# Grouped attention of a four-layer kernel: 128-column matmuls cut into column tiles of 32

### Which function is being tuned?

```python
def _L2_xattn_ref(hidden_states, encoder_hidden_states, Wq, Wk, Wv, Wo, q_norm_w, k_norm_w):
    ...
    q = (hidden_states @ Wq).reshape(B, S, N_HEADS, HEAD_DIM)
    k = (encoder_hidden_states @ Wk).reshape(B, S_enc, N_KV_HEADS, HEAD_DIM)
    v = (encoder_hidden_states @ Wv).reshape(B, S_enc, N_KV_HEADS, HEAD_DIM)
    q = rms_norm(q, q_norm_w)
    k = rms_norm(k, k_norm_w)
    ...
    scores = jnp.einsum('bqhd,bkhd->bhqk', q, k) * scale
    probs = jax.nn.softmax(scores, axis=-1)
    out = jnp.einsum('bhqk,bkhd->bqhd', probs, v)
    out = out.reshape(B, S, N_HEADS * HEAD_DIM)
    return out @ Wo
```

### Which lines change?

The matmuls of the projections, the scores, the values products and the output are each replaced by up to four, one for every 32 columns of the stationary operand (`stripes(m)` gives the slices; 82 columns make three, 100 or 128 make four). Each writes its own 32 PSUM partitions, with the same moving operand. The transposes (`turn` and `transpose`) stay as they were, over the whole array.

```diff
-        def products(out, m, t, kv, b):
+        def products(bank, m, t, kv, b):
             for c in range(DC):
                 for j, (x, y) in enumerate(PARTS):
-                    last = nc.tensor.matmul(out, k.context.parts[:, b, x, c, MOFF[t]:MOFF[t] + m], gw.Wkv[:, kv, y, c, :],
-                                            start=(c == 0 and j == 0), stop=(c == DC - 1 and j == 2))
+                    for at in stripes(m):
+                        last = nc.tensor.matmul(k.psum[at, bank, :], k.context.parts[:, b, x, c, MOFF[t] + at.start:MOFF[t] + at.stop],
+                                                gw.Wkv[:, kv, y, c, :], start=(c == 0 and j == 0), stop=(c == DC - 1 and j == 2))
             return last
...
                 for c in range(DC):
-                    last = nc.tensor.matmul(k.psum[0:m, bank, :], k.XT[:, c, b * S:(b + 1) * S],
-                                            gw.Wq[:, c, q * KVW:(q + 1) * KVW], start=(c == 0), stop=(c == DC - 1))
+                    for at in stripes(m):
+                        last = nc.tensor.matmul(k.psum[at, bank, :], k.XT[:, c, b * S + at.start:b * S + at.stop],
+                                                gw.Wq[:, c, q * KVW:(q + 1) * KVW], start=(c == 0), stop=(c == DC - 1))
...
                 for j, (q, key) in enumerate(PARTS):
-                    last = nc.tensor.matmul(k.psum[0:S, SC + g, 0:n], QT[:, q, h, :],
-                                            KT[:, key, h // GRP, g * BANK:g * BANK + n], start=(j == 0), stop=(j == 2))
+                    for at in stripes(S):
+                        last = nc.tensor.matmul(k.psum[at, SC + g, 0:n], QT[:, q, h, at],
+                                                KT[:, key, h // GRP, g * BANK:g * BANK + n], start=(j == 0), stop=(j == 2))
...
                 for j, (v, x) in enumerate(PARTS):
-                    last = nc.tensor.matmul(k.psum[:, OUT, 0:2 * S], V[0:MSZ[t], v, t, g * HD2:(g + 1) * HD2],
-                                            pt[0:MSZ[t], p % 2, x, t, :, :].rearrange("p h n -> p (h n)"),
-                                            start=(t == 0 and j == 0), stop=(t == MT - 1 and j == 2))
+                    for at in stripes(HD2):
+                        last = nc.tensor.matmul(k.psum[at, OUT, 0:2 * S], V[0:MSZ[t], v, t, g * HD2 + at.start:g * HD2 + at.stop],
+                                                pt[0:MSZ[t], p % 2, x, t, :, :].rearrange("p h n -> p (h n)"),
+                                                start=(t == 0 and j == 0), stop=(t == MT - 1 and j == 2))
...
             for n in range(2):
-                last = nc.tensor.matmul(k.psum[0:S, Y, n * D:(n + 1) * D], ot[:, p % 2, n * S:(n + 1) * S],
-                                        gw.Wo[:, 2 * p + n, :], start=True, stop=True, skip_group_check=True)
+                for at in stripes(S):
+                    last = nc.tensor.matmul(k.psum[at, Y, n * D:(n + 1) * D], ot[:, p % 2, n * S + at.start:n * S + at.stop],
+                                            gw.Wo[:, 2 * p + n, :], start=True, stop=True, skip_group_check=True)
```

More of the change, by code:

```diff
@@ L1766, in project @@
             if j < MT:
-                last = products(k.psum[0:m, bank, :], m, j, 0, b)
+                last = products(bank, m, j, 0, b)
             else:
@@ L1789, in project_values @@
                 pe.wait_ge(v_ready, b * MT + t - 1)
-            products(k.psum[0:m, VB + t % 2, :], m, t, 1, b).then_inc(vp_done, 1)
+            products(VB + t % 2, m, t, 1, b).then_inc(vp_done, 1)
         def turn(j, b):
```

### What does the profiler show before the change?

One profiled execution on the slowest core, in us unless ns is written; L12 is line 12 of the kernel. 1 busy time (PEld: TensorE's weight loads), 2 busy tenths in 40 slices (PEclk: granted clock), 3 DMA queues, 4 the chain that ended last, 5 costly groups with the idle time before them and its releaser, 6 DMA issues.

```text
span 632.8 us, 16123 instructions; the slowest of 8 cores (625.9 to 632.8 us)
## 1 busy us (share of the span) xinstructions
PE 591.9 (94%) x6733; PEld 456.3 (72%) x6733; DVE 429.0 (68%) x1052; ACT 338.1 (53%) x727; POOL 82.5 (13%) x129
## 2 busy tenths in 40 slices
PE   7789899999999999999999999999999999999995
PEld 5356667778996899455577776645677789998594
DVE  5957888756436356797788886987788865344425
ACT  4758788783223123576666664865666642223321
POOL 2311411110320034000000000000000002761000
PEclk9989999999999999999999999999999999999999
DMA  8930000000469235300000000000000001557100
GB/s 244 298 103 3 4 5 4 5 5 1 157 208 329 65 100 184 117 0 1 1 1 2 0 1 1 2 1 0 1 2 1 1 1 51 168 183 238 39 1 13
DMA packets 17602, 40.24 MB, mean 64 GB/s; under 512 B 1938, under 2 KB 12054, under 8 KB 17274
## 3 DMA queue, kind: packets, MB, share of 16 engines
q1 hardware_dynamic: 17530, 39.22, 19.2%
HBM read 39.01 MB, written 0.20 MB: 62 GB/s over the span
## 4 chain that ended last, share of the span: by engine, by line
PE 69%; ACT 14%; DVE 12%; issue 3%; DMA 1%; SPq 0%; DVEq 0%; ACTq 0%
PE psum L1033 11%; ACT g_pr L1918 7%; PE psum L1755 7%; PE psum L1040 6%; PE psum L1816 6%; PE psum L657 5%; PE psum L640 5%; PE psum L605 4%; PE psum L1840 4%; PE psum L1826 3%; PE psum L1410 2%; PE psum L1774 2%; DVE g_mx L2009 2%; PE psum L1853 2%; PE psum L1431 2%
## 5 line engine op out<-in xcount | busy, mean ns | idle before, releaser
L1098 POOL TENSOR_TENSOR m_h<-m_hu,m_WB 128x200 f32<-128x200 f32 x56 | 37.0, 664 | 395.4 <-ACT m_WB L1086 352.2
L728 ACT ACTIVATE a_pr<-psum 128x800 f32<-128x800 f32 (+1 forms) x96 | 76.6, 832 | 19.3 <-PE psum L640 18.3
L1033 PE MATMUL psum<-XT,W 128*128 128x200 f32 x448 | 84.8, 334 | 0.0
L1816 PE MATMUL psum<-g_KT,g_QT 128*100 128x512 f16 (+1 forms) x288 | 67.8, 369 | 8.8 <-ACT g_pr L1918 8.2
L1033 PEld LDWEIGHTS psum<-XT,W 128*128 128x128 f32 x448 | 75.4, 190 | 0.1
L1929 ACT ACTIVATE g_pt<-psum 128x500 f16<-128x500 f32 (+1 forms) x96 | 44.4, 500 | 49.3 <-PE psum L1826 49.3
L1755 PE MATMUL psum<-g_Wkv,ctx_parts 128*128 128x512 f16 (+1 forms) x288 | 68.4, 379 | 0.0
L2021 DVE TENSOR_TENSOR g_pt<-psum,g_pt 128x500 f16<-128x500 f32 (+1 forms) x96 | 51.5, 566 | 22.8 <-ACT g_pt L1929 22.8
L1918 ACT ACTIVATE g_pr<-psum,g_nb,g_pos 100x512 f32<-100x512 f32 x64 | 60.5, 957 | 11.4 <-DVE g_nb L2014 11.4
L657 PE MATMUL psum<-a_pr,h_vs 128*9 128x100 f32 (+1 forms) x1536 | 56.6, 252 | 4.3 <-issue 4.3
L1816 PEld LDWEIGHTS psum<-g_KT,g_QT 128*100 128x100 f16 x288 | 32.8, 124 | 36.8 <-ACT g_pr L1918 18.8
(11 more groups left out here) (281 smaller groups left out, 968.0 us busy)
## 6 DMA issues: line engine op xcount, KB each, us to landing
W<-in_L_W SPq DMA_DIRECT2D x28, 768.0 KB, 4.6
c_values<-in_ctx SPq DMA_DIRECT2D x4, 1280.0 KB
g_Wq<-in_L_Wq SPq DMA_DIRECT2D x1, 2048.0 KB, 18.7
g_Wo<-in_L_Wo SPq DMA_DIRECT2D x1, 2048.0 KB, 23.0
h_ctxT<-in_ctxT SPq DMA_DIRECT2D x1, 1444.0 KB, 15.9
h_ctxT<-in_ctxT SPq DMA_DIRECT2D x1, 932.0 KB, 11.9
c_values<-in_ctx SPq DMA_DIRECT2D x8, 82.0 KB
h_Wkv<-in_L_WkvT SPq DMA_DIRECT2D x1, 512.0 KB, 7.2
```

Source lines behind the costliest of these rows:

```text
L728: nc.scalar.activation(pr[0:m, n % 2, r, :, :], k.psum[0:m, bank:bank + 2, 0:4 * S], ACT.Exp).then_inc(exp_done, 1)
L1033: last = nc.tensor.matmul(k.psum[:, at + c % BUF, 0:T], weights.gate_up(first + c, n, w), k.XT[:, w, :], start=(w == 0), stop=(w == DC - 1))
L1816: last = nc.tensor.matmul(k.psum[0:S, SC + g, 0:n], QT[:, q, h, :], KT[:, key, h // GRP, g * BANK:g * BANK + n], start=(j == 0), stop=(j = ...
```

### How long did it take before?

| what | before |
|---|---|
| median of 3 runs | 636.58 us (636.45 to 677.32) |
| profiled execution, its own time | 634.72 us |
| span of its slowest core | 632.8 us |
| spans of the 8 cores | 625.9 to 632.8 us |
| TensorE matmul busy | 591.9 us, 94% of the span, 6733 matmuls |
| VectorE, ScalarE, GpSimd busy | 429.0, 338.1, 82.5 us |
| granted TensorE clock, mean | 0.990 to 0.995 of full speed |

### What did the forecast say?

The prediction took TensorE to bound the grouped attention and priced 64 round trips between tiled and whole work at 28 us, less 6 us absorbed by idle time: 636.6 + 28 - 6 = 659 us, range 642 to 680 us.

### What happened to the run time?

Change in run time: +1.4%.

The kernel after the change takes 646.48 us (median of 4 runs, 645.65 to 665.17) against 637.32 us before (4 runs): a ratio of 1.0141, 95% interval 1.0116 to 1.0166, so 9.0 us more (7.4 to 10.6). That is slower, but by less than half of the 22 us forecast, and by less than 2%.

What follows compares the result with a forecast made beforehand.

Steps and rivals of the forecast that it cites:

- the 22 us forecast: Grouped stage: 28 us for round trips less 6 us absorbed, taking the kernel from 636.6 to 659 us.
- TensorE bounds the stage, so what is added to its order moves the end: Grouped attention: TensorE busy 33.32 of 34.00 us in projections, 84.84 of 90.00 in head steps; only small gaps absorb additions.
- Column tiles neither cost nor save streaming time: Grouped stage matmuls: four column tiles side by side take one whole matmul's time, 1.29 us for the same work either way.
- 64 changes of mode there and back: Grouped stage: 32 turned projection items and 32 heads, one round trip each at an estimated 0.44 us, 28 us together.
- The way into the whole array at 0.13 us: Before each transpose: 0.13 us lost, from first-layer tiled matmuls leaving the way free at 14.87 and transposes beginning at 15.00.
- The way back into tiles at 0.31 us: After each transpose: 0.31 us lost, from first-layer tiled work that could follow at 12.84 but begins at 13.15.
- The way to the other side that the prediction named as the strongest: Waits after transposes belong elsewhere; a mode change costs about 0.1 us, half absorbed: about 641 us; within 2% given 17%.
- Idle time that takes up some of it, 6 us: Head steps: about 3 of the idle 5 us per batch entry absorb some round-trip cost, 6 us in all.
- 80% for slower by over 2%: Whole kernel: chance given to slower by over 2%, beside 17% for within 2% and 3% for faster by over 2%.

### Why was the prediction wrong in size and right in kind?

**The main cause.** The change makes the kernel slower (646.48 against 637.32 us, ratio 1.0141) because TensorE now changes between column tiles and the whole array around every transpose, and each round trip costs it about a quarter of a microsecond: 1.99 us for a projection item instead of 1.73, and 10.51 us instead of 10.11 for a pair of heads, which has two round trips and hides part of one. Over 64 round trips the grouped attention took 12.0 us more (273.7 against 261.7 us). Experiments tell this from the number of pieces. With only the scores of the heads tiled the stage took 4.5 us more, and with only the middle one of their three PSUM banks tiled, a third of the pieces and the same 32 round trips, 4.4 us more. With one more round trip per head and fewer pieces than after the change it took another 4.2 us. With every matmul and every transpose of the stage tiled (the transposes made by ordinary matmuls) a projection item took 2.17 us against 2.19 us whole.

**TensorE bounds the stage, so what is added to its order moves the end: right in the main.** Nothing but TensorE's order changed, and the stage grew by 12.0 us. In the heads the bound is shared: of the 10.11 us of a pair the chain of waits spends 3.00 on ScalarE, between five transposes and the scores that wait for the exponentials.

**Column tiles neither cost nor save streaming time: right.** Nine whole score matmuls and 36 tiled ones both take 1.83 us, 18 whole values products and 72 tiled ones both 1.54 us. This was read from the first layer, and held even at 200 columns, where a tile has only 21 ns (1.54 us / 72). The Trainium skill's page "TensorE: Matmul & The Clock Gate", section "Measured speedup vs the span model", gives about 4 ns of overhead per further tile; in the steady streams of this chain none shows (1.54 us for 18 whole and for 72 tiled matmuls).

**64 changes of mode there and back: right.** 32 lie around the projected items and 32 in the head steps. With the projections alone tiled the stage took 7.4 us more, with the scores alone 4.5 us.

**The way into the whole array at 0.13 us: right.** After the change the transposes of a projection item start 1.41 us after the item's first matmul, before it 1.29: 0.12 us.

**The way back into tiles at 0.31 us: wrong, and this is the step that failed.** The prediction took it from one place in the first layer, where two whole transposes start at 12.62 us, tiled work "could follow at 12.84", and begins at 13.15. After the change the way back costs 0.14 us (0.58 us from the first transpose to the next tiled matmul, where it was 0.44). The tiled work at 13.15 had waited for something else, which the trace of before shows on VectorE and on the weight path:

```profile
12.40 0.69 DVE L781 COPY a_raw<-psum 128x512 f32<-128x512 f32 x1 [1.23 <-PE psum L605]
13.14 0.16 PEld L605 LDWEIGHTS psum<-h_Wkv,h_ctxT 128*32 128x32 f32 x8 [0.23 <-DVE a_raw L781]
```

The copy that frees that PSUM bank ends at 12.40 + 0.69 = 13.09 us, and the load follows at 13.14, put down to that copy. So some 0.17 of the 0.31 us belonged to the copy (an estimate, 0.31 - 0.14). TensorE's own row showed no idle time there, since the transposes' modelled ends covered it; the row of the weight loads did. With 0.26 us for a round trip in place of 0.44, the prediction's sum is 64 x 0.26 = 17 us, less its 6 us, or 11 us: 648 us, where 646.48 was measured. The way to the other side that the prediction named as the strongest, that these waits belong to something else, is what happened on the way back; its price of only 0.1 us a round trip is not. The measured time lies in the stated range of 642 to 680 us only because that range left much room below the sum.

**Idle time that takes up some of it, 6 us: about right.** At 0.26 us each the 64 round trips would be 17 us, and the stage grew by 12. TensorE's waits for the exponentials on core 7 fell from 8.2 to 5.0 us. In each steady pair of heads one of the four changes costs nothing, because the scores wait for the exponentials at that time: 0.40 us of about 0.53 reach the end.

**Left out: the clock behind the stage.** In the two profiled executions what follows the stage became about 1.6 us shorter (mean of the cores 114.9 and 113.3 us), as the granted clock there was 0.82 in ten microseconds of before on core 7 and 1.00 after. Whether the change had a part in that is not shown: with only the scores tiled two cores had it again. Stage and tail together give 10.4 us as a mean of the cores, inside the measured 7.4 to 10.6. The whole times point the same way. In a later series the kernel before took 635.30 to 635.64 us in the four executions in which two to four of its cores had a mean clock of 0.981 to 0.984, and 632.42 us in one without such a core; the kernel after had no such core in the executions of 645.65 to 647.11 us. That may be why part of the stage's 12.0 us does not show in the ratio.

**The chances.** 80% for slower by over 2% rested on the 22 us; the sum with the right price lies at 1.7%, just under that line.

**What is known of the mechanism.** At a change the weight path stands idle for 0.42 us on the way there and 0.17 us on the way back, waiting for nothing that the profile shows, and the next weights are no longer loaded under the running matmuls. The Trainium skill's page "TensorEngine Tiling (Array Packing)", section "Key Properties", says that changing the tiling mode drains TensorE. The trace agrees as far as it goes: a change costs 0.12 to 0.15 us here. Whether the time is the drain alone or the weight load that it lays open was not told apart. Between fp16 matmuls on both sides a round trip cost 0.24 us, too.

### What carries over to other kernels?

Count the changes between whole-array and tiled work before cutting matmuls into tiles: each round trip cost 0.24 to 0.27 us of a busy TensorE here, and fp16 products cut into tiles gave nothing in return. Where some operation must stay whole, keep its neighbours whole as well. To tile everything avoids the changes, but here it needed the transposes made by ordinary matmuls, and the kernel took 673.09 us. And before a gap in a trace is priced as the cost of an event, look at the row of the weight loads and at whoever frees the buffer: a second cause may end at the same moment.

### What did the runs show of the hardware that was not expected?

Turns of fp32 data by ordinary matmuls are faster in column tiles than whole when the moving operand is short: 24 records of 100 columns took 2.55 us whole and the same work in tiles 1.98 us. With 128 columns there was no such gain (a projection item took 2.19 and 2.17 us). The cause is open.

At a granted clock of 1.00 the length of the grouped stage was nearly the same on all cores of an execution (261.6 to 261.7 us before, 273.6 to 273.9 after), while whole times vary by several us; only with all transposes tiled as ordinary matmuls did it spread, from 298.4 to 301.6 us. Stretches with a granted clock of 0.81 to 0.82 of full speed came and went, mostly in the last layer's attention: with only the scores tiled, what follows the stage took 113.2 to 113.4 us on six cores and 119.2 and 119.3 us on the two that had such a stretch (0.81). With only the projections tiled four cores had it before and into the grouped stage, too: their mean clock in the stage was 0.97, and it took 275.8 to 276.1 us instead of 269.0. The Trainium skill's page "TensorE: Matmul & The Clock Gate", section "Seeing it yourself", describes a limit that takes a whole die to 13/16 of the clock when three of its cores run dense matmuls; the level agrees with these rows. But here it took two cores of a die and left the other two at full clock in the same stretch, with all eight running the same program, and the mean clocks of the cores differ from one execution of a program to the next.
